# Loads issued in the order of need and paced by the first attention layer, and weight products issued by shape

### Which function is being tuned?

```python
# x: 2 sequences of 1024 tokens, width 256, float32; every layer is x = x + f(layernorm(x))
x = x + _L0_attn_ref(_layernorm(x), q_kernel, k_kernel, v_kernel, out_kernel)
x = x + _L0_ffn_ref(_layernorm(x), weight, bias)          # binarised weight
x = x + _L1_attn_ref(_layernorm(x), W_c, W_cp, W_qc, W_qr, W_kc, W_kr, W_v, W_o, ...)
...                                                        # L1 ffn, L2 and L3 attention and ffn

def _L0_attn(x):                                           # 16 heads, 4 key/value heads, head width 128
    q, k, v = x @ q_kernel, x @ k_kernel, x @ v_kernel
    q = q * cos + _rotate_half(q) * sin                    # rotary tables by position
    k = k * cos + _rotate_half(k) * sin
    logits = tanh((q * scale) @ k.T / 50.0) * 50.0         # only inside a window of 128 positions
    probs = softmax(where(mask, logits, neg))
    return concat_heads(probs @ v) @ out_kernel
```

### What was edited?

SyncE now issues, in this order: the first block of x, the key weights, the first quarter of both rotary tables, the second block of x, the first query weights, the value weights, the other query weights, and the third and fourth block of x. The rest of the tables, the output weights in two halves, and the weights of the later layers are each issued when a count of finished units (the weighted sums of the attention) is reached. Only the first block of x is normalised and transposed before the key projection; the second follows the value projection, the third and fourth stand at units 4 and 6 of the first step, with their statistics and scaling between the units on VectorE. In the feed-forward, 8 heads' products of one shape are issued, then those of the next shape. Two semaphores of L1's latents become one, with counts to match.

```diff
--- before.py
+++ after.py
@@ -248,8 +248,8 @@
         W.o = W.sb("o", [P, NH, D])
         W.cos = W.sb("cos", [P, SEQ])
         W.sin = W.sb("sin", [P, SEQ])
-        W.k_in, W.v_in, W.q_first_in, W.q_rest_in, W.o_in, W.rope_in = \
-            (W.sem(n) for n in ("k_in", "v_in", "q_first_in", "q_rest_in", "o_in", "rope_in"))
+        W.k_in, W.v_in, W.q_first_in, W.q_rest_in, W.o_in, W.rope_in, W.rope_rest_in = \
+            (W.sem(n) for n in ("k_in", "v_in", "q_first_in", "q_rest_in", "o_in", "rope_in", "rope_rest_in"))
         FIRST = GROUP * HD
 
         @G.block.sync
@@ -257,18 +257,23 @@
 
             by_rows = lambda name: G.dram[name].rearrange("(k p) n -> p k n", p=P)
             q = by_rows("L0_attn_q_kernel")
+            begin, rest = slice(0, LANES * P), slice(LANES * P, SEQ)
+            cos, sin = G.dram["l0_cos"], G.dram["l0_sin"]
+            G.load_x(sp, 0)
             for dst, src, sem in ((W.k[:], by_rows("L0_attn_k_kernel"), W.k_in),
-                                  (W.q[:, :, 0:FIRST], q[:, :, 0:FIRST], W.q_first_in),
-                                  (W.cos[:], G.dram["l0_cos"], W.rope_in), (W.sin[:], G.dram["l0_sin"], W.rope_in),
+                                  (W.cos[:, begin], cos[:, begin], W.rope_in), (W.sin[:, begin], sin[:, begin], W.rope_in)):
+                sp.dma_start(dst, src).then_inc(sem, 16)
+            G.load_x(sp, 1)
+            for dst, src, sem in ((W.q[:, :, 0:FIRST], q[:, :, 0:FIRST], W.q_first_in),
                                   (W.v[:], by_rows("L0_attn_v_kernel"), W.v_in),
-                                  (W.q[:, :, FIRST:], q[:, :, FIRST:], W.q_rest_in),
-                                  (W.o[:], G.dram["L0_attn_out_kernel"].rearrange("(h p) n -> p h n", p=P), W.o_in)):
+                                  (W.q[:, :, FIRST:], q[:, :, FIRST:], W.q_rest_in)):
                 sp.dma_start(dst, src).then_inc(sem, 16)
-            other_loads(sp)
-        l0_attn_tiles(nc, G, W, norm, nx, between)
-
-
-def l0_attn_tiles(nc, G, W, norm, nx, between):
+            for n in range(2, NBLOCKS):
+                G.load_x(sp, n)
+        l0_attn_tiles(nc, G, W, norm, nx, other_loads, between)
+
+
+def l0_attn_tiles(nc, G, W, norm, nx, other_loads, between):
 
 
 
@@ -296,6 +301,7 @@
         turned = ph.ps("turned", [P, BLK])
         y = ph.ps("y", [P, LANES, D])
 
+        late_bank = y[:].rearrange("p a d -> p (a d)")
         UNITS = NKV * LANES
         MASKS = 4
         KB, QB = NKV // 2, NH // 2
@@ -356,15 +362,39 @@
             body(STEPS - 1, 1, None)
 
         with Stage(nc, G) as block:
+            @block.sync
+            def _(sp):
+
+                def after(t, units):
+
+                    sp.wait_ge(pv_done, now(t, UNITS, units, credit=True))
+
+                begin = slice(LANES * P, SEQ)
+                after(0, 2)
+                sp.dma_start(W.cos[:, begin], G.dram["l0_cos"][:, begin]).then_inc(W.rope_rest_in, 16)
+                sp.dma_start(W.sin[:, begin], G.dram["l0_sin"][:, begin]).then_inc(W.rope_rest_in, 16)
+                o = G.dram["L0_attn_out_kernel"].rearrange("(h p) n -> p h n", p=P)
+                for half in range(2):
+                    after(0, 4 + 2 * half)
+                    heads = slice(half * NH // 2, (half + 1) * NH // 2)
+                    sp.dma_start(W.o[:, heads], o[:, heads]).then_inc(W.o_in, 16)
+                for n, _ in enumerate(other_loads(sp)):
+                    after(1 + n // 4, 1 + 2 * (n % 4))
+
             @block.gpsimd
             def _(pool):
 
                 nc.gpsimd.memset(v[:, :, :, :, HD:HD + 1], 1.0).then_inc(ones_ready, 1)
                 nc.gpsimd.memset(probs[:, :, 1], 0.0).then_inc(ones_ready, 1)
-                for s in range(NBLOCKS):
+                for s in range(2):
                     norm.rstd(pool, s)
 
                 def mask(t, u):
+
+                    if t == 0 and u in (2, 4):
+                        pool.wait_ge(masked, u * MASKS)
+                        norm.rstd(pool, 1 + u // 2)
+                        pool.wait_ge(G.rstd_ready, norm.base + 2 + u // 2)
 
                     if u == 1 and t:
                         pool.wait_ge(masked, now(t, MASKS * UNITS, MASKS))
@@ -402,8 +432,7 @@
                 pe.sem_inc(pv_done, UNITS)
                 pe.sem_inc(turn_done, UNITS)
                 pe.sem_inc(y_done, 1)
-                spare = [score[:, 0], score[:, 1], pv[:, 0], pv[:, 1]]
-                norm.turn(pe, 0, spare[0])
+                norm.turn(pe, 0, score[:, 0])
 
                 def free_bank(t, n):
 
@@ -445,8 +474,6 @@
                 def project_values(t):
 
                     if t == 0:
-                        for s in range(1, NBLOCKS):
-                            norm.turn(pe, s, spare[s])
                         pe.wait_ge(W.v_in, 16)
                     for b in range(LANES):
                         n = V_BANK + b
@@ -455,6 +482,8 @@
                             ins = nc.tensor.matmul(proj[:, n % 2], G.xnT[:, k, 0, (t * LANES + b) * P:(t * LANES + b + 1) * P], W.v[:, k, :],
                                                    start=(k == 0), stop=(k == KC - 1))
                         ins.then_inc(proj_done, 1)
+                    if t == 0:
+                        norm.turn(pe, 1, late_bank)
 
                 def scores(t, par, u):
 
@@ -515,9 +544,11 @@
 
                 def body(t, par, nxt):
                     if t == 0:
-                        norm.wait(pe, NBLOCKS - 1)
                         pe.wait_ge(W.q_rest_in, 16)
                     for u in range(UNITS):
+                        if t == 0 and u in (4, 6):
+                            norm.wait(pe, u // 2 - 1)
+                            norm.turn(pe, u // 2, late_bank)
                         scores(t, par, u)
                         for j in q_banks(u):
                             project(t, W.q, q_bank(j), j)
@@ -536,7 +567,8 @@
                     last = range(NKV - 1, NKV)
                     pe.wait_ge(x_added, before(t, 1, 1))
                     if t == 0:
-                        pe.wait_ge(W.o_in, 16)
+                        norm.wait(pe, NBLOCKS - 1)
+                        pe.wait_ge(W.o_in, 2 * 16)
                     if nxt is not None:
                         project_keys(nxt)
                     else:
@@ -565,13 +597,9 @@
                 act.wait_ge(G.const, 1)
                 nc.scalar.copy(warm[:], G.minus_half[:])
                 act.wait_ge(ones_ready, 2)
-                spare = [score[:, 0], score[:, 1], pv[:, 0], pv[:, 1]]
-                norm.out(act, 0, spare[0])
+                norm.out(act, 0, score[:, 0])
 
                 def begin(t, par):
-                    if t == 0:
-                        for s in range(1, NBLOCKS):
-                            norm.out(act, s, spare[s])
                     for b in range(LANES):
                         act.wait_ge(proj_done, now(t, BANKS, V_BANK + b + 1, credit=True))
                         n = t * LANES + b
@@ -583,6 +611,8 @@
                             if tile < TILES:
                                 ins = nc.scalar.copy(v[rows, tile % SLOTS_V, c, :, 0:HD], src[rows])
                         ins.then_inc(v_ready, 1)
+                    if t == 0:
+                        norm.out(act, 1, late_bank)
 
                 def softmax_part(t, u):
 
@@ -616,6 +646,8 @@
                 def body(t, par, nxt):
                     for u in range(UNITS):
                         softmax_part(t, u)
+                        if t == 0 and u in (4, 6):
+                            norm.out(act, u // 2, late_bank)
                         if u >= 2:
                             evacuate(t, u - 2)
                     evacuate(t, UNITS - 2)
@@ -631,12 +663,10 @@
                 dve.sem_inc(rotated, ROPES)
                 dve.sem_inc(enc_done, UNITS)
                 dve.sem_inc(x_added, 1)
-                for s in range(NBLOCKS):
+                for s in range(2):
                     dve.wait_ge(G.x_in[s], 16)
                     norm.stats(dve, s)
-                    if s:
-                        norm.scale(dve, s - 1)
-                norm.scale(dve, NBLOCKS - 1)
+                    norm.scale(dve, s)
                 dve.wait_ge(W.rope_in, 2 * 16)
                 H = HD // 2
 
@@ -689,6 +719,11 @@
                             .then_inc(enc_done, 1)
 
                     for u in range(UNITS):
+                        if t == 0 and u in (3, 5):
+                            norm.scale(dve, 1 + u // 2)
+                        if t == 0 and u in (1, 3):
+                            dve.wait_ge(G.x_in[2 + u // 2], 16)
+                            norm.stats(dve, 2 + u // 2)
                         banks = q_banks(u)
                         for j in banks[:1]:
                             rope(t, par, "q", j)
@@ -702,6 +737,8 @@
                             nx.scale(dve, t - 1)
                         if t and u % 2 == 0:
```

(50 more changed lines are left out.)

### Where does the old version spend its time?

How to read it: one execution, slowest core, us unless ns; L and a number is a source line. 1 busy time by engine, 2 the same in 40 slices (tenths; PEclk the granted TensorE clock), 3 DMA queues, 4 the chain that set the end, 5 groups by cost and what they waited for, 6 DMA issues and landing times.

```text
span 960.1 us, 12190 instructions; the slowest of 8 cores (954.9 to 960.1 us)
## 1 busy us (share of the span) xinstructions
PE 891.5 (93%) x4164; PEld 568.0 (59%) x4164; DVE 589.4 (61%) x1355; ACT 361.8 (38%) x753; POOL 265.2 (28%) x354
## 2 busy tenths in 40 slices
PE   4899999999999899988989999996999998999996
PEld 3677777786786454454555555454445376665655
DVE  5753763653616576695877898971443347736685
ACT  0543443434421554483534454440432314331151
POOL 1120321312214264642334343332121320102141
PEclk9999999999999998999999999998999999999998
DMA  8900000000002100033455755553810000000000
GB/s 243 291 1 1 1 2 0 1 1 1 1 12 67 56 0 1 0 77 77 114 151 129 181 133 125 138 121 78 248 39 1 0 1 1 1 0 1 1 1 11
DMA packets 32733, 55.40 MB, mean 58 GB/s; under 512 B 8088, under 2 KB 20640, under 8 KB 32544
## 3 DMA queue, kind: packets, MB, share of 16 engines
q1 hardware_dynamic: 32672, 54.63, 22.1%
HBM read 26.04 MB, written 0.26 MB: 27 GB/s over the span
## 4 chain that ended last, share of the span: by engine, by line
PE 61%; DVE 21%; issue 7%; ACT 3%; DMA 2%; POOL 2%; SPq 2%; PEld 1%; PEldq 1%; DVEq 0%; POOLq 0%; ACTq 0%
PE l1a_score L1468 7%; PE l0a_proj L424 5%; PE l0a_y L533 4%; PE l0a_pv L494 4%; PE l1a_pv L1485 4%; DVE l1a_score L1551 4%; PE f2b_hid L2600 3%; PE f1b_hid L1782 3%; PE l1a_pv L1499 3%; PE l0a_score L476 3%; DVE l1a_probs L1558 2%; PE f2b_out L2630 2%; PE f1b_hid L1793 2%; DVE l0a_rope_b L655 2%; DVE l0a_rope_b L656 2%
## 5 line engine op out<-in xcount | busy, mean ns | idle before, releaser
L1551 DVE CUSTOM_DVE_ANT_0 l1a_score<-l1a_score,l1w_future 128x128 f32<-128x128 f32 (+7 forms) x128 | 95.6, 752 | 41.7 <-PE l1a_score L1468 40.6
L387 POOL TENSOR_SCALAR_AFFINE_SELECT l0a_probs<-l0a_probs 64x256 f32<-64x256 f32 x112 | 48.5, 433 | 175.3 <-ACT l0a_probs L600 160.1
L1468 PE MATMUL l1a_score<-l1w_kA,l1q_q 128*128 128x512 f32 (+3 forms) x192 | 75.2, 501 | 4.0 <-DVEq L98 2.4
L1468 PE MATMUL l1a_score<-l1w_kB,l1q_q 128*128 128x512 f32 (+3 forms) x192 | 74.8, 499 | 2.4 <-ACT l1a_probs L1526 2.3
L202 POOL TENSOR_TENSOR g_rstd<-g_veps,g_minus_half 128x2 f32<-128x2 f32 x29 | 20.4, 704 | 204.6 <-DVE g_veps L196 204.1
L1526 ACT ACTIVATE g_slot<-l1a_score,l1a_neg_max 128x128 f32<-128x128 f32 (+6 forms) x64 | 46.5, 728 | 66.6 <-DVE l1a_neg_max L1551 57.2
L1526 ACT ACTIVATE l1a_probs<-l1a_score,l1a_neg_max 128x256 f32<-128x256 f32 (+6 forms) x64 | 48.2, 754 | 47.0 <-DVE l1a_neg_max L1551 40.8
L494 PEld LDWEIGHTS l0a_pv<-l0a_v,l0a_probs 128*128 128x128 f32 x480 | 57.0, 192 | 13.6 <-issue 12.1
L494 PE MATMUL l0a_pv<-l0a_v,l0a_probs 128*128 128x129 f32 x480 | 60.6, 279 | 4.5 <-DVE l0a_enc L687 4.5
L424 PE MATMUL l0a_proj<-g_xnT,l0w_q 128*128 128x256 f32 x256 | 59.3, 384 | 2.2 <-DVE l0a_rope_b L656 2.2
L1430 POOL COPY l1w_q<-g_slot 32x768 f32<-32x768 f32 (+4 forms) x44 | 37.9, 861 | 81.7 <-DVE g_slot L1558 68.3
(11 more groups left out here) (397 smaller groups left out, 1801.0 us busy)
## 6 DMA issues: line engine op xcount, KB each, us to landing
l1w_rot<-l1a_probs SPq DMA_DIRECT2D x48, 128.0 KB, 2.3
l1w_q<-g_slot SPq DMA_DIRECT2D x36, 128.0 KB, 2.4
l1w_q<-g_slot SPq DMA_DIRECT2D x36, 96.0 KB, 2.2
l1w_rot<-l1a_probs SPq DMA_DIRECT2D x36, 96.0 KB, 2.2
l1w_q<-g_slot SPq DMA_DIRECT2D x24, 112.0 KB, 2.3
l1w_rot<-l1a_probs SPq DMA_DIRECT2D x24, 112.0 KB, 2.3
f2w_w<-in_f_w SPq DMA_DIRECT2D x2, 1280.0 KB
l0w_o<-in_L_attn_out_kernel SPq DMA_DIRECT2D x1, 2048.0 KB, 22.5
```

The source lines that it names most:

```text
L387: nc.gpsimd.affine_select(out=part[at, :, at], in_=part[at, :, at], compare_op=ALU.is_ge, fill=0.0, base=0, pattern=[[0, GROUP], [sign, P ...
L1468: ins = nc.tensor.matmul(out[:, lo:hi], Q.q[:, h // 2, h % 2, i * P:(i + 1) * P], keys[:, b, lo:hi], start=True, stop=True)
L1551: nc.vector.tensor_tensor_reduce(scores_of(n), scores_of(n), W.future[:, SEQ - (n // NH + 1) * P:SEQ], -1.0, FAR, ALU.add, ALU.min, neg_ma ...
```

### How long did it take before?

| what | value |
|---|---|
| time, median of 3 runs | 981.34 us (978.84 to 984.89) |
| the profiled execution's own time | 961.82 us |
| its span on the slowest core (core 2) | 960.1 us |
| TensorE busy | 891.5 us, 93% of the span |
| VectorE, ScalarE, GpSimd busy | 589.4, 361.8, 265.2 us |
| TensorE, VectorE busy in 0 to 10 us | 1.12, 4.37 us; DMA 173 GB/s |
| in 10 to 20 us | 6.63, 4.41 us; DMA 289 GB/s |
| in 20 to 30 us | 8.22, 9.22 us; DMA 292 GB/s |
| in 40 to 60 us | 18.89, 13.98 us; DMA 117 GB/s |
| granted TensorE clock, mean of the core | 0.984 |

### What did the forecast say?

Where the change acts, the prediction took first loads to bound the kernel up to about 30 us, then TensorE. Its terms, -6 + 1.8 + 2.5 + 1.5 - 2.5 = -2.7, gave 978.6 us, range 968 to 986.

### What happened to the run time?

Run time stayed within half a per cent, up by 0.38%.

The changed kernel takes 983.6 us (median of 18 runs; 981.55 for the kernel before, 18 runs beside them). In most executions of either kernel (13 of 18) some cores run at a lower clock and the time is some 2% longer (15% in one run of the last experiment), so the comparison, and every time of a run from here on, is of the others. The ratio is 1.0038, 95% interval 1.0022 to 1.0053: the change makes the kernel about 3.7 us slower (mean 965.7 us against 962.0). The profiled execution took 966.84 us (961.82 before), its slowest core 965.1 us (960.1).

A forecast was written before the change was run, and what follows sets the result against it.

The forecast's parts named there:

- The start: First loads: keys at about 8.5 us, rotations at about 12, first scores from 30.59 to about 24.6 us: minus 6.
- The transposes and norms of three blocks moved into the first step: First step's TensorE stream: transposes of x blocks 1 to 3, formerly hidden under waits, now cost plus 1.8 us.
- The wait for the output weights: Before the second step's key projection: second half (1 MB) issued only 3.3 us before TensorE asks, plus 2.5 us.
- VectorE's wait for the feed-forward's weights: Step 1, before the first unit's normalisation: some of a 3 to 4 us wait shows, plus 1.5 us.
- The weight products by shape: Absorbing products: eight heads save at most 3.1, likely 2.5 us; a quicker first half only idles.
- strongest way to slower: Paced loads late at both places add some 7 us; with keys no earlier, about 992 us; slower by over 1%: 0.10.

The follow-up runs named there:

- the last experiment: Changed kernel with output and feed-forward weights issued earlier, plus 26 unread transposes in TensorE's wait between product halves: 956.0 us, 0.995 of the kernel before.

### Why the prediction of a small gain was wrong

The main cause: the loads that were postponed came too late, and where TensorE waited for one, the idle time cost twice on most cores, once as a wait and once as a lower clock behind it. In the changed kernel TensorE waits 2.2 to 3.8 us for the second half of the first layer's output weights, and on six of eight cores the next projection then runs in part at the lower clock and takes 5.4 to 6.7 us instead of 3.6. Issued two units earlier (a unit is one key/value head and 128 queries, eight of them make a step), these weights alone bring the end of the first attention layer from 287.0 to 283.2 us (median of the cores), and the kernel from 1.0038 of the one before to 1.000 (960.84 us, one run). With the feed-forward's weights issued earlier as well, that end stands at 280.2 us, 2.9 us earlier than before the change, and the kernel takes 959.0 us, less than the 960.9 of the kernel before beside it.

The forecast was a gain of 2.7 us and a time between 968 and 986 us. The time, 983.6 us, lies in that range, which is wider than the whole effect; the direction was wrong. Step by step:

- **The start, forecast 6 us earlier.** Right in its mechanism, too large in size. On the slowest cores of the two profiled executions the first scores moved from 30.59 to 25.84 us, 4.75 us. The first rotation came at 13.25 us, not at 12: just before it VectorE normalises the second block of x, which landed only at 10.55 us. And the forecast read its start from the one core that was the latest of eight: the scores of the second unit began at 35.1 us there and at 33.0 in the median; afterwards they begin at 29.6, a gain of 3.4 us.
- **The transposes and norms of three blocks moved into the first step, forecast at 1.8 us.** Too dear, as far as it can be read: with both postponed loads put early, the stretch from the second unit to the feed-forward, which holds two of the three blocks, takes 250.8 us against 250.2, so 0.6 us. The other block's transposes stand in the start.
- **The wait for the output weights, forecast at 2.5 us.** This step failed. The wait was sized well (2.2 to 3.8 us), but only as a wait; what comes behind it was put at nothing, as if TensorE went on at the pace it had. On the slowest core, after 3.38 us of idling the granted clock was 0.50 from 66 to 70 us and 16 records took 6.74 us instead of 3.62. On the two cores that kept the clock at 1.00 they took 3.69 us. The Trainium skill ("TensorE: Matmul & The Clock Gate", section "What's actually happening") says that the lower clock is the default state and that activity releases it; the trace agrees with the release, with 0.50 behind the wait and 1.00 again from 74 us on, after TensorE had worked without a pause. Wait and clock together were 4.0 to 6.7 us on the six cores; 3.8 us of it came back at the end of the layer when the load was issued earlier, and VectorE's next wait grew by 1.6 us then (medians of the cores).
- **VectorE's wait for the feed-forward's weights, forecast at 1.5 us.** The wait was there, 3.0 to 4.5 us on the eight cores, as long as the last load takes to land, because it is issued in the moment in which VectorE asks. Taken away after the first one was, it gave 3.0 us at the end of the layer. So the forecast had the right place and half of the size. How much of the loss each of the two loads carries depends on the order in which they are put right; together it is 6.8 us.
- **The weight products by shape, forecast to save 2.5 us.** This step failed as well. These are the small products of weights for the second attention layer, issued in two halves of eight heads; the second half must wait for VectorE's additions to x. Issue by shape does make eight heads quicker: 4.74 us against 8.02 head by head, both at full clock, so 3.3 us, more than forecast and more than the 3.1 that it called the most. The Trainium skill ("TensorEngine Tiling (Array Packing)", section "Key Properties") says that a change of tiling mode drains TensorE; that agrees with the 0.39 us without a weight load before each head's wide weights in the trace before the change, which are gone within a group of one shape, though no run shows the drain by itself. But the forecast looked at the quicker first half only as harmless idling. It leaves TensorE idle for 3.49 us until VectorE's last addition, the clock falls, and the second half then takes 7.71 us on the slowest core. Between the feed-forward's first transposes and the next layer's first key product the eight cores took 26.6 to 29.2 us, 28.2 to 28.3 before: almost nothing gained in the middle (28.0). With the two loads early and the idle time filled by 26 transposes that nothing reads, the same stretch takes 25.0 us on all cores.

The sum by the medians of the cores at the end of the first attention layer: -3.4 for the start, +0.6 for the moved norms, +3.0 for VectorE's wait, +3.8 for the output weights with the clock behind them, together +4.0, and 287.0 - 283.1 = 3.9 us were measured. The products add 315.1 - 287.0 - (311.4 - 283.1) = -0.2. That leaves 3.7 us, which is the ratio of 1.0038. The terms are differences between the same executions, so that they close is no second proof. Held against the forecast, the start is off by 2.6 us, the products by 2.3, VectorE's wait by 1.5, the output weights by 1.3, and the moved norms by 1.2 the other way: the two late loads made the kernel slower, but the two gains that did not come are the larger part of the forecast's error.

The forecast did name late loads as its strongest way to slower, at both places, but priced them as loading time alone; and its "some 7 us" for them is 3.6 + 2.5 = 6.1 us by its own figures.

What stays open: why the feed-forward's bias took 5.1 us to land where the output weights come early and 3.3 us in the changed kernel, why the clock came back at different points of the second half of the products, so that it took anything from 6.3 to 8.9 us on the eight cores behind the same 3.4 to 3.5 us of idling, and why two cores that waited 2.30 and 2.36 us for the output weights kept their clock while two others that waited 2.24 and 2.26 us did not.

### What carries over to other kernels?

A load that is postponed to a point in the program needs that point to lie at least its measured landing time ahead of its first use: here 1 MB with eight cores loading took 6.6 us from issue to landing on the slowest core (5.4 to 7.1 on the eight), and it was issued some 3.4 us ahead. A new wait of TensorE should be priced as the wait plus what the work behind it costs at half clock, which made it some 1.5 to 1.9 times as dear on six of eight cores here. And making a part quicker that ends ahead of another engine can be worth nothing or less; check what TensorE does until then, and fill the gap if it must stay.

### What did the runs show of the hardware that was not expected?

Waits of nearly the same length (2.24 to 2.36 us, four cores of one execution) were followed by a lower clock on two cores and not on the two others: the projection behind them took 5.38 and 3.69 us. Twenty-six transposes of 128 x 128, 3.06 us in all, were enough to keep the clock at 1.00 on the slowest core through a gap that otherwise ended with 0.69 over the next 5 us; the work behind the gap took 4.73 to 4.74 us on all eight cores, and 6.3 to 7.9 without them.
